# Attention in one Trainium2 kernel: small steps moved from VectorE to GpSimd and ScalarE, a causal mask of 64-row products, another order of units, earlier operand loads

## The edit

- The three-part split of the maxima (two casts, two subtractions, twice a step) goes from VectorE to GpSimd. VectorE keeps the final reduction with negation.
- The copy of the transposed maxima out of PSUM goes from VectorE to ScalarE. ScalarE also copies the transposed output out of PSUM to SBUF; VectorE takes the reciprocals from there, later in the step, and GpSimd does the division.
- The banks of the ring are released by VectorE for S and by ScalarE for M and E, over two semaphores.
- The causal mask in the maxima, one product of 128 rows and 512 columns after each diagonal unit, becomes two products of 64 rows, of 512 and of 256 columns. The masks are built on GpSimd at the end of the first routing phase.
- STEP has another order of the same items.
- The 18 loads of the first group's operands are spread over token groups 2 to 6 of the projection phase, before over 4 to 7.

```diff
@@ -161,9 +161,6 @@
     nc.gpsimd.affine_select(out=sh.before[:], in_=sh.before[:], compare_op=ALU.is_gt, fill=0.0, base=0,
                             pattern=[[1, P]], channel_multiplier=-1).then_inc(consts, 1)
 
-    link(nc.gpsimd.memset(sh.mask_qk[:], 0.0))
-    nc.gpsimd.affine_select(out=sh.mask_qk[:], in_=sh.mask_qk[:], compare_op=ALU.is_ge, fill=BIG, base=0,
-        pattern=[[0, 4], [-1, P]], channel_multiplier=1).then_inc(consts, 1)
     iota = lambda out, pattern, base, cm: nc.gpsimd.iota(
         out, pattern, base=base, channel_multiplier=cm, allow_small_or_imprecise_dtypes=True)
     iota(sh.em8[:], [[1, E]], -E, 0).then_inc(consts, 1)
@@ -175,6 +172,27 @@
     iota(sh.part_id[:], [[0, 1]], 0, 1).then_inc(consts, 1)
     iota(sh.trash[:], [[P, SLOTS]], TRASH, 1).then_inc(consts, 1)
     pool.wait_ge(consts, CONSTS)
+
+
+def build_masks(nc, sh, link):
+
+    sel = nc.gpsimd.affine_select
+    half = P // 2
+    link(nc.gpsimd.memset(sh.mask_sel[:], 0.0))
+    for s in range(2):
+        cols = sh.mask_sel[:, s, half * s:half * (s + 1)]
+        for base in (0, half):
+            link(sel(out=cols, in_=cols, compare_op=ALU.not_equal, fill=1.0, base=base, pattern=[[1, half]],
+                     channel_multiplier=-1))
+
+    blocks = [[0, 4], [-1, P]]
+    for part, base in ((sh.mask_qk, 0), (sh.mask_upper, -half)):
+        link(nc.gpsimd.memset(part[:], 0.0))
+        link(sel(out=part[:], in_=part[:], compare_op=ALU.is_ge, fill=BIG, base=base, pattern=blocks,
+                 channel_multiplier=1))
+    link(sel(out=sh.mask_upper[:], in_=sh.mask_upper[:], compare_op=ALU.is_ge, fill=0.0, base=-half,
+             pattern=[[0, 4], [0, P]], channel_multiplier=1))
+    link(nc.gpsimd.tensor_tensor(sh.mask_qk[:], sh.mask_qk[:], sh.mask_upper[:], ALU.add))
 
 
 def load_weights(sp, sh, a):
...
@@ -377,6 +395,8 @@
             nc.gpsimd.tensor_tensor(at_hi[:, :, 1, :], at_hi[:, :, 0, :],
                                     sh.tile_id[:].rearrange("p (t o) -> p t o", o=1)
                                     .to_broadcast([P, NT, SLOTS]), ALU.mult).then_inc(hi_times_tile, 1)
+            if f == 0:
+                build_masks(nc, sh, link)
 
         @blk.scalar
         def _(act):
...
@@ -802,18 +822,20 @@
         def _(sp):
             load_back(nc, sp, sh, back)
 
+            loads = operand_rows(sh, 0, 0)
+            FIRST_LOAD, LAST_LOAD = 2, G - 2
             for g in range(G):
                 b, half = g // 2, g % 2
-                if g == G // 2:
-
+                if g == FIRST_LOAD - 1:
+                    sp.wait_ge(q_op_cleared, NG)
+                    sp.dma_start(sh.zero_dram, sh.q_op[1][0:MROWS, :, :]).then_inc(zero_stored, 16)
+                if g == FIRST_LOAD:
                     for n in range(2):
                         for k in range(2):
                             sp.wait_ge(parts_stored[n][k], 16)
-                    sp.wait_ge(q_op_cleared, NG)
-                    sp.dma_start(sh.zero_dram, sh.q_op[1][0:MROWS, :, :]).then_inc(zero_stored, 16)
                     sp.wait_ge(zero_stored, 16)
-                if g >= G // 2:
-                    for dst, src in operand_rows(sh, 0, 0)[g - G // 2::G - G // 2]:
+                if FIRST_LOAD <= g <= LAST_LOAD:
+                    for dst, src in loads[g - FIRST_LOAD::LAST_LOAD - FIRST_LOAD + 1]:
                         sp.dma_start(dst, src).then_inc(sh.op_loaded[0], 16)
                 for n in range(2):
                     sp.wait_ge(third_ready, 2 * g + n + 1)
...
@@ -893,9 +915,9 @@
         sp.dma_start(dst, src).then_inc(sh.op_loaded[g], 16)
 
 
-STEP = """C0.0 S6 C0.1 S4 C1.0 S7 C1.1 S2 S3 P0 M1 E0 E1 S1 C2.0 S0 P1 S9 C2.1 S8 S5 C3.0 S10 C3.1 S22 P2
-S32 C4.0 S21 C4.1 S28 P3 S34 S31 C5.0 C5.1 S24 S19 P4 M0 C6.0 S17 C6.1 S35 S26 P5 C7.0 S16 C7.1 S12 S25 P6
-S11 C8.0 S30 S27 C8.1 S20 P7 S18 S13 C9.0 C9.1 S33 S29 P8 S23 S14 P9 S15"""
+STEP = """S2 S5 S4 C0.0 E0 S1 C0.1 S9 M1 C1.0 S8 S6 S7 C1.1 S0 P0 S3 E1 C2.0 C2.1 S24 S15 P1 C3.0 S29 S26 C3.1 P2
+S10 S33 S11 C4.0 C4.1 S14 P3 S22 M0 C5.0 S21 C5.1 S16 S19 P4 S20 S27 C6.0 C6.1 S28 P5 S12 C7.0 S18 S35
+C7.1 P6 S25 C8.0 S30 S13 C8.1 S23 P7 S17 C9.0 C9.1 S32 S31 S34 P8 P9"""
 
 
 def attention_phase(nc, sh):
...
@@ -936,6 +958,15 @@
     NPRO = len(prologue_ring)
     ring_first = [NPRO + sum(len(ring_items(i)) for i in range(n)) for n in range(NSTEP + 1)]
     NBANK = 3
+    ring = list(prologue_ring)
+    for n in range(NSTEP):
+        ring += ring_items(n)
+    ring += [("E", 0), ("E", 1)]
+    by_dve = [sum(kind == "S" for kind, _ in ring[:i]) for i in range(len(ring) + 1)]
+    by_act = [i - by_dve[i] for i in range(len(ring) + 1)]
+    carried = [entry for entry in step_items(1) if entry[0] in "ME"]
+    output_place = [carried.index(("E", half)) + 1 for half in range(2)]
+    transposed = [[i for i, entry in enumerate(ring) if entry == ("M", half)] for half in range(2)]
 
     segments = [[(0, 0, 512)], [(1, 128, 384), (3, 384, 128)], [(2, 256, 256)],
                 [(0, 512, 512)], [(1, 512, 512)], [(2, 512, 512)], [(3, 512, 512)], [(4, 512, 512)],
...
@@ -946,6 +977,7 @@
                  for unit in segments]
     ND = sum(len(d) for d in diagonals)
     FIRST_HIGH, LAST_LOW = 3, 2
+    RECIP_AFTER = 12
     unit_columns = [sum(width for _, _, width in unit) for unit in segments]
 
     with ExitStack() as ctx:
...
@@ -1009,9 +1043,39 @@
             augment(0, 0)
             augment(0, 1)
 
-            nc.gpsimd.tensor_tensor(sh.x[:], sh.x[:], sh.bobc[:].rearrange("p (o d) -> p o d", o=1)
-                                    .to_broadcast([P, NT, D]), ALU.add).then_inc(bias_added, 1)
+            link = serial(pool, sh.pool_steps)
+            link(nc.gpsimd.tensor_tensor(sh.x[:], sh.x[:], sh.bobc[:].rearrange("p (o d) -> p o d", o=1)
+                                         .to_broadcast([P, NT, D]), ALU.add))
+            def split_max(group, half):
+
+
+                done = (group * 2 + half) * 3
+                nm, rm = neg_max[:, half], remain[:, half]
+                part = lambda i: split_view[:, half, :, i, :]
+                pool.wait_ge(negated, group * 2 + half + 1)
+                if group:
+                    pool.wait_ge(ring_full, transposed[half][group - 1] + 1)
+                nc.gpsimd.tensor_copy(part(0), nm).then_inc(split_step, 1)
+                pool.wait_ge(split_step, done + 1)
+                nc.gpsimd.tensor_tensor(rm, nm, part(0), ALU.subtract).then_inc(split_step, 1)
+                pool.wait_ge(split_step, done + 2)
+                nc.gpsimd.tensor_copy(part(1), rm).then_inc(split_step, 1)
+                pool.wait_ge(split_step, done + 3)
+                nc.gpsimd.tensor_tensor(part(2), rm, part(1), ALU.subtract).then_inc(split_ready, 1)
+
+            def divide(n):
+                for half in range(2):
+                    pool.wait_ge(rden_ready, 2 * n + half + 1)
+                    tiles, cols = slice(n // NG * TB + half * HT, n // NG * TB + (half + 1) * HT), n % NG * GH * HD
+                    nc.gpsimd.tensor_tensor(sh.att[:, tiles, cols:cols + GH * HD].rearrange("p t (h d) -> p t h d", d=HD),
+                                            heads[half][:, :, :, 0:HD],
+                                            rden[half][:].rearrange("p (t h o) -> p t h o", h=GH, o=1)
+                                            .to_broadcast([P, HT, GH, HD]), ALU.mult).then_inc(att_done, 1)
+
+            pool.wait_ge(split_cleared, 1)
+            split_max(0, 0)
             for n in range(NSTEP):
+                split_max(n, 1)
                 for u in range(NU):
                     if diagonals[u]:
 
...
@@ -1021,28 +1085,60 @@
                         nc.gpsimd.affine_select(out=block, in_=block, compare_op=ALU.is_ge, fill=0.0, base=0,
                                                 pattern=[[0, 2], [0, 2], [1, P]], channel_multiplier=-1) \
                           .then_inc(masked, 1)
+                    if u == LAST_LOW:
+                        if n + 1 < NSTEP:
+                            split_max(n + 1, 0)
+                        if n:
+                            divide(n - 1)
                 if n + 2 < NSTEP:
                     pool.wait_ge(o_high_done, n + 1)
                     augment((n + 2) // NG, (n + 2) % NG)
+            divide(NSTEP - 1)
+            pool.wait_ge(att_done, 2 * NSTEP)
 
         @blk.scalar
         def _(act):
 
             act.sem_inc(o_low_read, 1)
             act.sem_inc(o_high_read, 1)
+            def carry(i, group):
+
+                kind, half = ring[i]
+                bank = ring_bank[i % NBANK]
+                act.wait_ge(ring_full, i + 1)
+                if kind == "M":
+                    nc.scalar.activation(neg_maxT[half][:], bank.bitcast(BF16)[0:GH * MROWS * HT, 0:P], ACT.Copy) \
+                      .then_inc(neg_maxT_ready, 1)
+                    act.wait_ge(neg_maxT_ready, group * 2 + half + 1)
+                    act.sem_inc(side_empty, 1)
```

(154 more changed lines are left out.)

## The program it belongs to

```python
B, T, D, H, Hd = 4, 1024, 128, 16, 8          # F, E = 512, 8 in the expert blocks
x = x + 0.5 * ffn(_layernorm(x))
z = _layernorm(x)
q = (z @ Wq + bq).reshape(B, T, H, Hd).transpose(0, 2, 1, 3)      # k and v alike
scores = jnp.einsum('bhqd,bhkd->bhqk', q, k) * Hd ** (-0.5)
scores = jnp.where(causal[None, None], scores, -jnp.inf)
probs = jax.nn.softmax(scores, axis=-1)
out = jnp.einsum('bhqk,bhkd->bhqd', probs, v)
x = x + out.transpose(0, 2, 1, 3).reshape(B, T, D) @ Wo + bo
x = x + 0.5 * ffn(_layernorm(x))
```

## The kernel as it stood

| | before |
|---|---|
| median of 3 runs | 828.95 us (827.21 to 830.16) |
| the profiled execution | 834.35 us, its span 832.6 us |
| TensorE busy, and share of the span | 684.1 us, 82% |
| VectorE busy | 644.2 us, 77% |
| ScalarE busy | 489.2 us, 59% |
| GpSimd busy | 325.5 us, 39% |
| from 330 to 630 us (amid attention): TensorE, VectorE, ScalarE, GpSimd | 277.04, 282.69, 209.00, 60.05 us of 300 |

### One profiled run, no edit

One profiled execution on the slowest core, in us unless ns is written; L12 is line 12 of the kernel. 1 busy time (PEld: TensorE's weight loads), 2 busy tenths in 40 slices (PEclk: granted clock), 3 DMA queues, 4 the chain that ended last, 5 costly groups with the idle time before them and its releaser, 6 DMA issues. The chain is left out here.

```text
span 832.6 us, 17442 instructions
## 1 busy us (share of the span) xinstructions
PE 684.1 (82%) x5497; PEld 357.0 (43%) x5544; DVE 644.2 (77%) x1654; ACT 489.2 (59%) x747; POOL 325.5 (39%) x390
## 2 busy tenths in 40 slices
PE   1449999476499999999999988989999776299997
PEld 1227777344133343333433333334433263167775
DVE  7856666375489999999999988899999078656664
ACT  6944444178016766867668665776677748334442
POOL 6256777667402122111221112112221224367775
PEclk9859999879559999999999999899999986589999
DMA  9711212226401110111101110111010000211121
GB/s 270 256 49 45 51 45 50 83 74 217 127 2 43 43 29 23 35 43 42 30 22 35 43 43 12 32 43 38 23 27 3 2 1 14 101 44 50 51 51 26
DMA packets 32194, 46.23 MB, mean 56 GB/s; under 512 B 8317, under 2 KB 19738, under 8 KB 31990
## 3 DMA queue, kind: packets, MB, share of 16 engines
q1 hardware_dynamic: 27126, 35.79, 13.8%
q0 software_dynamic: 4992, 9.44, 4.8%
HBM read 30.02 MB, written 16.10 MB: 55 GB/s over the span
## 5 line engine op out<-in xcount | busy, mean ns | idle before, releaser
L1089 DVE TENSOR_REDUCE block_max<-psum 128x4 f32<-128x512 f32 x576 | 366.7, 684 | 20.3 <-PE psum L1151 10.9
L1038 ACT ACTIVATE a_probs<-psum 128x1024 f32<-128x1024 f32 (+1 forms) x320 | 283.3, 940 | 132.2 <-PE psum L1178 131.2
L1021 POOL TENSOR_SCALAR_AFFINE_SELECT a_probs<-a_probs 128x512 f32<-128x512 f32 x128 | 80.1, 636 | 334.7 <-ACT a_probs L1038 334.6
L1151 PE MATMUL psum<-k_op,q_op 64*128 64x128 bf16 (+2 forms) x1280 | 183.0, 272 | 20.9 <-PEq L702 14.2
L1203 PE MATMUL psum<-a_probs,v_aug 128*32 128x512 f32 (+3 forms) x1536 | 159.7, 504 | 2.2 <-ACT a_probs L1038 1.1
L1178 PE MATMUL psum<-q_op,k_op 64*128 64x512 bf16 (+3 forms) x768 | 132.7, 335 | 17.1 <-DMA q_op<-neg_max_dram 10.4
L1151 PEld LDWEIGHTS psum<-k_op,q_op 64*128 64x128 bf16 x1280 | 78.5, 96 | 129.4 <-DVE block_max L1089 89.7
L607 DVE TENSOR_TENSOR e_hid<-psum,b_bc 128x512 f32<-128x512 f32 x78 | 54.0, 692 | 67.5 <-PE psum L646 67.5
L559 POOL DMA_INDIRECT e_xg<-row_dram,gather_row x78 | 76.2, 978 | 37.1 <-issue 20.4
L676 PE MATMUL psum<-w_sb,e_hT 128*128 x624 | 85.8, 280 | 3.0 <-ACT e_hT L592 3.0
L592 ACT ACTIVATE e_hT<-psum 128x512 f32<-128x512 f32 x78 | 46.6, 597 | 69.8 <-PE psum L656 69.8
(11 more groups left out here) (149 smaller groups left out, 713.4 us busy)
## 6 DMA issues: line engine op xcount, KB each, us to landing
row_dram<-att_sb SPq DMA_DIRECT2D x8, 524.0 KB, 2.7
q_dram<-q_parts SPq DMA_DIRECT2D x8, 384.0 KB, 2.9
k_dram<-q_parts SPq DMA_DIRECT2D x8, 384.0 KB, 3.1
q_op<-q_dram SPq DMA_DIRECT2D x32, 96.0 KB
k_op<-k_dram SPq DMA_DIRECT2D x32, 96.0 KB
q_op<-q_dram SPq DMA_DIRECT2D x96, 32.0 KB
k_op<-k_dram SPq DMA_DIRECT2D x96, 32.0 KB
x_sb<-in_x SPq DMA_DIRECT2D x4, 512.0 KB, 6.1
```

The source lines that it names most:

```text
L1021: nc.gpsimd.affine_select(out=block, in_=block, compare_op=ALU.is_ge, fill=0.0, base=0, pattern=[[0, 2], [0, 2], [1, P]], channel_multipli ...
L1038: nc.scalar.activation(probs[u % 2][:, pair, :, cols], scores[pair].rearrange("p (h q) -> p h q", q=QW)[:, :, cols], ACT.Exp, scale=SCALE) ...
L1089: nc.vector.tensor_reduce(places(what), bank.rearrange("p (a q) -> p a q", q=P), axis=AX.X, op=ALU.max).then_inc(ring_empty, 1)
L1151: ins = nc.tensor.matmul(bank[:, col:col + width * P], q_op[g][rows, h // 2, t * P:(t + 1) * P], k_op[g][rows, h // 2, j * P:(j + width) * ...
```

## On the chip

The kernel now needs 2.9% less time.

The changed kernel took 803.83 us (median of 4 runs, 800.6 to 806.43), the kernel before 828.08 us beside it (4 runs). The ratio is 0.9714, 95% interval 0.9681 to 0.9747: 24 us faster.

A forecast was written before the change was run, and what follows sets the result against it. The prediction took VectorE to set the pace in attention, with TensorE next. From 829 us it took 25, 1 and 3.5 and added 1, giving 800.5; it stated 802 us, range 786 to 822.

The forecast's parts named there:

- The step of attention: In attention: moving VectorE's small work could save 2.4 us a step; 1.7 counted, 25 us over 15 steps.
- the maxima ahead of the first step: In the prologue, where only maxima run: mask products occupying half the array's rows give perhaps 1 us.
- the operand loads: End of the projections: without loads ahead of them the last stores leave about 4 us sooner, counted as 3.5 us.
- the building of the masks: On GpSimd before the gathers: it falls into a gap and costs about nothing.
- the end of attention: Last step, which has no maxima: its output passes three engines one after the other, 1 us more.
- The four small operations that stayed: VectorE in an attention step: two final reductions and two reciprocals stay, about 0.9 us.
- TensorE's idle time: In attention: weight loads for the maxima idle 56.3 us of 300 behind VectorE, some 4.9 us a step.
- The strongest way to the other side: Attention: TensorE waits on GpSimd's split and ScalarE's Exp, stalling the ring 2.5 us a step; about 834 us; slower 0.08.

## Looking back

### Why the prediction was right in its time and wrong in its cause

The time was forecast well: 802 us, measured 803.83. The reasons were not, and so close a match is partly luck. The step of attention was sized rightly for a wrong reason. Of the smaller terms, the maxima ahead of the first step gained 2 us more than was said, and the operand loads, the building of the masks and the end of attention gained less or cost more.

**The step of attention, 1.7 us shorter, 25 us in all.** The size came out as said: 25.94 to 24.25 us. The step of the prediction that failed is the attribution: that VectorE alone set the pace, and that moving its small work off would bring the 1.7 us while TensorE, idle some 4.9 us a step behind VectorE, could follow. With the small work moved alone a step took 25.0 us, and the kernel 821.9 us against 826.3. With the new masks added, still in the old order of units and with the earlier loads, it took 24.89 us and 813.54 us. With everything changed but the mask it took 25.75 us a step and 825.67 us, a ratio of 0.9986 (0.9970 to 1.0001) to the kernel before. New masks alone took 831.03 us against 827.8, with an unchanged step of 25.94.

So the main cause of the outcome is three parts together: VectorE's relief, the mask products of 64 rows and the order of units. The relief alone gives 0.94 of the 1.69 us a step; the other 0.75 us come only when the mask products use the unit's own 64 rows of the array and the order of units is the new one. That it is the 64 rows, and not the place or the number of the mask products, is shown by the kernel whose same products went over all 128 rows, with nothing else changed: 841.51 us against 803.83. No run left VectorE its small work with both the new mask and the new order. But with the new mask alone VectorE is busy 50.2 of every 51.9 us, so without relief a step could gain 0.85 us at most. The four small operations that stayed were said to take about 0.9 us, by a reciprocal's 0.26; four times that is 1.04, and they measured 0.87.

**TensorE's idle time was read as slack.** 56.3 us of waits for VectorE in 300 were taken for room of 4.9 us a step. But that idle time is spread over the step as waits for single banks of a ring of three. At other places TensorE was the late one: ahead of the first step a masked unit took it 1.08 us, where VectorE empties a bank in 0.63 us. An average over the step hides that. The right question was which stretches of the step are short of TensorE, and those with masked units, whose mask product took 128 rows, are such stretches.

**The mask products: "perhaps 1 us" in the maxima ahead of the first step, and room for TensorE.** This is the term that was mis-sized. The trace allowed a better guess: VectorE waited 0.39 us at each of six masked units there. Putting the old mask back cost 21.8 us: 2.2 us ahead of the first step, and 1.5 us in each of 15 undisturbed steps; in the two traces the 15 steps differ by 20.2 us. The Trainium skill, page "TensorE: Matmul & The Clock Gate", section "Part 3: Packing small matmuls — row/col tiling", says that small matmuls placed in different tiles of the array can run at the same time. The traces agree: with the mask in the unit's own 64 rows the next unit's products, in the other 64, start 0.20 us after the mask product has started, over 128 rows they start behind it.

**The order of units.** The prediction gave it no term of its own. The changed kernel with the old order took 813.54 us, 9.7 us more, and its VectorE stands idle 1.30 us in every step where the transposition of the maxima and the two of the output stand together and take all three banks of the ring; so the trace reads, no run moved these alone. The strongest way to the other side named another wait, of 2.5 us a step: that the transposition of the maxima would wait for its split, now on GpSimd. It is not in the traces. In the old order the split ended 1.7 us before the transposition began, in the changed kernel 1.1 us before (394.75 and 395.88 us). It was the kernel before whose TensorE waited for the split, 0.83 us a step, when VectorE did it. The order is no gain by itself: with the old mask a step took 25.75 us in the new order and 25.0 us in the old one.

**The operand loads, 3.5 us.** Attention does start 3.1 us sooner after the last split (7.0 instead of 10.05 us). But the earlier loads stand ahead of stores in SyncE's queue, ScalarE then waits for a free buffer, and the groups end later. From the start of the projections to attention the phase took 55.8 instead of 57.2 us: 1.3 us were won. All traces agree: 56.9 to 57.2 us in the three kernels with the old loads, 55.4 to 55.8 us in the five with the new ones. The mechanism was right, its cost on the other groups was left out.

**Building the masks costs nothing.** Wrong about the gap: the building took 8.7 us, of which the four selections of 64 columns took 3.52, and the first gather left at 56.2 instead of 52.9 us. What this costs the kernel isn't settled. New masks alone made the kernel before 3.2 us slower, and in the traces the projections begin later wherever the new masks are built, at 163.5 to 165.7 us instead of 161.2 to 161.8. But two kernels that differ in the building alone had medians of 825.52 and 825.67 us.

**The end of attention, 1 us more.** It was 2.3 us. The outputs pass three engines as foreseen; besides, in the profiled execution TensorE's granted clock was 0.83 from 636 to 646 us, right behind attention, where it had been 1.00 before.

### What to carry to other kernels

When two engines feed each other through a small ring, neither's average of busy or idle time tells who sets the pace; look for the stretches where the order of waits turns round. Here relief of one engine alone gave 0.94 us a step, of the other alone nothing, and both with an order fitted to them 1.69. A product over the whole height of the array, between products that need half of it, ends the overlap of the halves: here a masked unit cost 1.30 us over 128 rows and 0.60 us with the same products over 64. Give such a product the same 64 rows, even if it then takes half as many columns again. An order of work that was fitted to one set of durations has to be fitted anew when they change: the same order was 0.75 us a step worse with one mask and 0.64 better with the other. And items that one engine no longer empties should not stand together in its ring: three in a row left it idle for 1.30 us.

### What was not expected of the hardware

- A product over 128 rows among those of 64 showed, by an estimate from the durations, about 0.24 us per masked unit above its columns at 1.2 GHz (1.08 us for 1,024 columns, 1.30 us for 1,280, at 0.82 us per thousand).
- GpSimd's selection on 128x64 bf16 took 0.88 us on average, while VectorE wrote the comparison tables of the routing, and the one on 128x512 bf16 took 0.64 us a little later.
- A cast of 16 columns on VectorE took 0.17 us as a rule, 0.42 us in the trace of before and 1.52 us in that of the new mask alone, both just where GpSimd added the bias to x over 4,096 columns. Both casts ended within 0.03 us of the end of that addition (227.90 and 227.87 us, 230.83 and 230.81). That one engine held up the other is likely by this; it was not tried.
- Between the store of the maxima and its reading back lay 1.36 us as a rule for the half of the maxima that ends a step, but 2.6 to 3.6 us one to four times in every trace. A step that began so was 0.9 to 4.8 us longer with the old order of units, 0.2 to 0.8 us in the changed kernel, and no longer at all in the three kernels with steps of 25.75 or 26.50 us, where the mask products take 128 rows in the new order. In half of the lengthened steps of the old order TensorE's granted clock was 0.89 to 0.94, in the others 1.00. Why the store took longer is not shown.
- Behind attention the clock granted to TensorE fell at once in the changed kernel (0.83) and some 10 us later in the one before.
